# Expert mixture's main loop: two batches per step on tiles of the TensorE array, the second relu moved into the weighting instruction

## What was changed

A step now treats two batches, one of each half of `xT`, and one pair of experts, and there are 8 rounds of 4 steps. The first matmul of each batch uses only the 64 rows of its half (a 64x128 weight, no zero padding), and the two write the two banks of one `ps1` tile. The second matmul is four products of 64x64, one per quarter of the array: batch 0's two experts on the diagonal, batch 1's two experts (whose order is swapped) off it. The third is two products with 64 output columns, one per batch, interleaved after each step instead of four in a row after each batch. ScalarE keeps only the first relu. The second batch norm's scale is multiplied into `w2` and its offset c goes into the expert bias: since relu(z + c) = max(z, -c) + c, VectorE makes max(z, -c) times the weight in one instruction over 128x1024, read from PSUM, and c times `Wo` is added to `bo` by four small matmuls in the gate. `ps2` has one buffer (of two banks) in place of two (of one bank), and the loop is unrolled. The gate loads 43 pieces instead of 23 and prepares the scaled weights, the swapped vectors and the bias.

```diff
+    w1 = m.sb("w1", [P, PAIRS, P])
+    w2 = [m.sb(f"w2{side}", [P, PAIRS, D]) for side in "ab"]
+    low = m.sb("low", [P, PAIRS])
-        LOADS = 23
+        LOADS = 35 + 8
...
+                for i, v in enumerate(SWAPPED):
+                    rows = slice(ROWSV + i * PAIRS, ROWSV + (i + 1) * PAIRS)
+                    for e in range(2):
+                        sp.dma_start(rowsv[rows, (1 - e) * D:(2 - e) * D],
+                                     ffn[v].rearrange("(q e) h -> e q h", e=2)[e]).then_inc(S["loaded"], 16)
...
+                    sp.dma_start(w2[0][side, :, :], w2_rows[k]).then_inc(S["loaded"], 16)
+                    sp.dma_start(w2[1][side, :, :], w2_rows[1 - k]).then_inc(S["loaded"], 16)
+                    for j in range(2):
+                        e = k if j == 0 else 1 - k
+                        for dst, v in ((g2[j][side, :, :], "g2"), (sd2[side, j, :, :], "v2")):
+                            sp.dma_start(dst, ffn[v].rearrange("(q e) k -> e q k", e=2)[e].partition_broadcast(D)).then_inc(S["loaded"], 16)
...
+                nc.scalar.activation(sd2[:, :, :, :], sd2[:, :, :, :], ACT.Sqrt)
...
+                nc.vector.reciprocal(sd2[:, :, :, :], sd2[:, :, :, :])
...
+                dve.wait_ge(S["bias_mm"], 1)
+                nc.vector.tensor_tensor(bo[:, :], bo[:, :], ps_y[0:ROWS, 0, :], ALU.add).then_inc(S["bo_ok"], 1)
 
                 dve.wait_ge(S["l_mm"], 1)
...
                 last.then_inc(S["l_mm"], 1)
+                pe.wait_ge(S["bias_sel"], 2)
+                for q in range(PAIRS):
+                    last = nc.tensor.matmul(ps_y[0:ROWS, 0, :], bias_sel[:, q, :, :].rearrange("p k e -> p (k e)"), wo[:, q, :],
+                                            start=q == 0, stop=q == PAIRS - 1)
+                last.then_inc(S["bias_mm"], 1)
...
-    ps1 = [m.ps(f"ps1{i}", [P, BLK]) for i in range(2)]
-    ps2 = [m.ps(f"ps2{i}", [P, BLK]) for i in range(2)]
+    ps1 = [m.ps(f"ps1{i}", [P, 2, BLK]) for i in range(2)]
+    ps2 = m.ps("ps2", [P, 2, BLK])
...
+            def first(s):
+                r, k, h, q = where(s)
+                if s >= 2:
+                    pe.wait_ge(S["h1_ok"], s - 1)
+                cols = slice(h * SEQ + k * BLK, h * SEQ + (k + 1) * BLK)
+                for a in range(2):
+                    side = slice(a * D, (a + 1) * D)
+                    last = nc.tensor.matmul(ps1[s % 2][:, a, :], w1[side, q, :], xT[side, cols], start=True, stop=True)
+                last.then_inc(S["h1_mm"], 1)
+
+            def second(s):
+                r, k, h, q = where(s)
+                pe.wait_ge(S["h1_ok"], s + 1)
+                if s >= 1:
+                    pe.wait_ge(S["h2w_ok"], s)
+                for a in range(2):
+                    for e in range(2):
+                        into = e if a == 0 else 1 - e
+                        last = nc.tensor.matmul(ps2[into * D:(into + 1) * D, a, :], w2[a][e * D:(e + 1) * D, q, :],
+                                                h1[e * D:(e + 1) * D, s % 2, a, :], start=True, stop=True)
+                last.then_inc(S["h2_mm"], 1)
+
+            def third(s):
+                r, k, h, q = where(s)
+                pe.wait_ge(S["h2w_ok"], s + 1)
+                if q == 0 and r >= 2:
+                    pe.wait_ge(S["o_read"], r - 1)
+                for a in range(2):
+                    last = nc.tensor.matmul(ps_w[r % 2][a * D:(a + 1) * D, :], wo[:, q, :], h2w[:, s % 2, a, :],
+                                            start=q == 0, stop=q == PAIRS - 1)
+                last.then_inc(S["o_mm"], 1)
...
+            for s in range(LAST + 2):
+                if s < LAST:
+                    first(s)
+                if 1 <= s <= LAST:
+                    second(s - 1)
+                if s >= 2:
+                    third(s - 2)
+                if s >= PAIRS + 2 and (s - 2) % PAIRS == 0:
+                    turn((s - 2) // PAIRS - 1)
+            turn(ROUNDS - 1)
...
-                        nc.scalar.activation(h2[:, i % 2, :], ps2[i % 2][:, :], ACT.Relu, bias=fold[:, 1, 1, q:q + 1],
-                                             scale=fold[:, 1, 0, q:q + 1]).then_inc(S["h2_ok"], 1)
...
+            def weigh(s):
+                r, k, h, q = where(s)
+                dve.wait_ge(S["h2_mm"], s + 1)
+                if s >= 2:
+                    dve.wait_ge(S["o_mm"], s - 1)
+                weights = wb[:, q, k * BLK:(k + 1) * BLK].unsqueeze(1).broadcast_to([P, 2, BLK])
+                nc.vector.scalar_tensor_tensor(h2w[:, s % 2, :, :], ps2[:, :, :], low[:, q:q + 1], weights,
+                                               ALU.max, ALU.mult).then_inc(S["h2w_ok"], 1)
...
+            for s in range(LAST):
+                weigh(s)
+                if s >= PAIRS and s % PAIRS == 0:
+                    copy_out(s // PAIRS - 1)
+                if s >= PAIRS and s % PAIRS == 2:
+                    finish(s // PAIRS - 1)
+            copy_out(ROUNDS - 1)
+            finish(ROUNDS - 1)
```

More of the change, by code:

```diff
@@ L1164, in expert_mixture @@
     VEC = ("b1", "g1", "be1", "m1", "v1", "b2", "g2", "be2", "m2", "v2")
+    SWAPPED = VEC[:5]
+    ROWSV = len(VEC) * PAIRS
     xT = m.sb("xT", [P, COLS])
-    w1 = m.sb("w1", [P, 2, PAIRS, P])
-    w2 = m.sb("w2", [P, PAIRS, P])
+    w1 = m.sb("w1", [P, PAIRS, P])
+    w2 = [m.sb(f"w2{side}", [P, PAIRS, D]) for side in "ab"]
     wo = m.sb("wo", [P, PAIRS, D])
@@ L1172, in expert_mixture @@
     br = m.sb("br", [P, E])
[L1173 to L1176, removed]
+    rowsv = m.sb("rowsv", [ROWSV + len(SWAPPED) * PAIRS, P])
+    vec = m.sb("vec", [P, len(VEC) + len(SWAPPED), PAIRS])
+    fold = m.sb("fold", [P, 3, 2, PAIRS])
+    sd = m.sb("sd", [P, 3, PAIRS])
+    g2 = [m.sb(f"g2{side}", [P, PAIRS, D]) for side in "ab"]
+    sd2 = m.sb("sd2", [P, 2, PAIRS, D])
+    low = m.sb("low", [P, PAIRS])
+    bias_sel = m.sb("bias_sel", [P, PAIRS, 3, 32])
     wb = m.sb("wb", [P, PAIRS, SEQ])
@@ L1179, in expert_mixture, with stage @@
     V = {n: i for i, n in enumerate(VEC)}
+    def stage(name, i):
+        return vec[:, len(VEC) + V[name + "1"] if i == 2 else V[name + "12"[i]], :]
     with ExitStack() as stack:
@@ L1197, in expert_mixture @@
         sel16 = pm.sb("sel16", [ROWS, PAIRS, P], BF16)
-        ps_v = pm.ps("ps_v", [P, len(VEC) * PAIRS])
+        ps_v = pm.ps("ps_v", [P, (len(VEC) + len(SWAPPED)) * PAIRS])
         ps_x = [pm.ps(f"ps_x{i}", [P, BLK]) for i in range(2)]
@@ L1203, in expert_mixture @@
         ps_y = pm.ps("ps_y", [P, 8, D])
-        names = ("zeroed", "loaded", "vec_tr", "root_in", "root_out", "x_ok", "xt_mm", "xt_sb", "l_mm", "exp_in", "exp_out",
+        names = ("bo_zeroed", "loaded", "bias_mm", "bias_sel", "bo_ok", "vec_tr", "root_in", "root_out", "x_ok", "xt_mm", "xt_sb", "l_mm", "exp_in", "exp_out",
                  "soft_ok", "wt_mm", "wt_sb", "wb_mm", "wb_sb", "sel_ok", "yb_mm", "yb_sb")
@@ L1218, in _ @@
                     n += 1
+                for i, v in enumerate(SWAPPED):
[3 more added lines that the diff above has]
+                                     ffn[v].rearrange("(q e) h -> e q h", e=2)[e]).then_inc(S["loaded"], 16)
+                        n += 1
                 for k in range(2):
@@ L1223, in _ @@
                 sp.dma_start(wo[:, :, :], ffn["Wo"].rearrange("(q e) h d -> (e h) q d", e=2)).then_inc(S["loaded"], 16)
-                sp.wait_ge(S["zeroed"], 1)
-                for k in range(3):
-                    sp.dma_start(bo[32 * k:32 * k + E, :], ffn["bo"]).then_inc(S["loaded"], 16)
+                w1_rows = ffn["W1"].rearrange("(q e) d h -> e d q h", e=2)
+                w2_rows = ffn["W2"].rearrange("(q e) h k -> e h q k", e=2)
                 for k in range(2):
@@ L1229, in _ @@
                     for e in range(2):
-                        sp.dma_start(w1[side, k, :, e * D:(e + 1) * D], ffn["W1"].rearrange("(q e) d h -> e d q h", e=2)[e]).then_inc(S["loaded"], 16)
-                    sp.dma_start(w2[side, :, side], ffn["W2"].rearrange("(q e) h k -> e h q k", e=2)[k]).then_inc(S["loaded"], 16)
-                assert n + 5 + 6 == LOADS
+                        at = e if k == 0 else 1 - e
+                        sp.dma_start(w1[side, :, at * D:(at + 1) * D], w1_rows[e]).then_inc(S["loaded"], 16)
+                    sp.dma_start(w2[0][side, :, :], w2_rows[k]).then_inc(S["loaded"], 16)
[4 more added lines that the diff above has]
+                            sp.dma_start(dst, ffn[v].rearrange("(q e) k -> e q k", e=2)[e].partition_broadcast(D)).then_inc(S["loaded"], 16)
+                sp.wait_ge(S["bo_zeroed"], 1)
+                for k in range(3):
+                    sp.dma_start(bo[32 * k:32 * k + E, :], ffn["bo"]).then_inc(S["loaded"], 16)
+                assert n + 13 + 8 == LOADS
                 sp.wait_ge(S["loaded"], 16 * LOADS)
@@ L1236, in _ @@
             def _(pool):
-                nc.gpsimd.memset(w1[:, :, :, :], 0.0).then_inc(S["sel_ok"], 1)
```

(135 more changed lines are left out.)

## The program it belongs to

```python
w = jax.nn.softmax(jnp.mean(x, axis=0) @ Wr + br, axis=-1)      # per token, over 8 experts
h = jnp.einsum('bfd,edh->bfeh', x, W1) + b1
h = jax.nn.relu(_bn(h, g1, be1, m1, v1))     # _bn: g*(h-m)*rsqrt(v+1e-3)+b
h = jnp.einsum('bfeh,ehk->bfek', h, W2) + b2
h = jax.nn.relu(_bn(h, g2, be2, m2, v2))
y = jnp.einsum('bfeh,ehd->bfed', h, Wo) + bo
return jnp.einsum('bfed,fe->bfd', y, w)
```

## Baseline

| what | value |
|---|---|
| median of three runs | 2974.61 us (2973.55 to 2979.16) |
| the profiled execution: time, span in the trace | 2973.81 us, 2971.8 us |
| TensorE, VectorE, ScalarE busy in the span | 85%, 29%, 54% |
| gate of the mixture, first instruction to first matmul of the loop | 741.1 to 817.8 us |
| main loop, first matmul to its last instruction (DVE L1465) | 817.8 to 1007.9 us |
| TensorE busy, 860 to 910 us and 910 to 960 us | 46.28 and 46.81 of 50 us, granted clock 1.00 in both |
| ScalarE busy, VectorE busy, 910 to 960 us | 24.88 and 15.98 of 50 us |

### Profiler output for the unedited kernel

How to read it: one execution, slowest core, us unless ns; L and a number is a source line. 1 busy time by engine, 2 the same in 40 slices (tenths; PEclk the granted TensorE clock), 3 DMA queues, 4 the chain that set the end, 5 groups by cost and what they waited for, 6 DMA issues and landing times. The chain is left out here.

```text
span 2971.8 us, 39066 instructions
## 1 busy us (share of the span) xinstructions
PE 2515.9 (85%) x16063; PEld 1038.0 (35%) x16063; DVE 868.0 (29%) x1627; ACT 1599.2 (54%) x2214; POOL 101.2 (3%) x112
## 2 busy tenths in 40 slices
PE   5533746658499799999999999999999999999856
PEld 3323645547333323233233233233233233233222
DVE  5476767667423520000000000000000000000164
ACT  3548575663255455555555555555555555555422
POOL 5300000000100000000000000000000000000010
PEclk9767767678599899999999999999999999999978
DMA  4212101111000000000000000000000000000001
GB/s 48 28 40 57 30 29 30 29 30 58 8 0 0 13 1 1 1 1 1 1 1 1 1 1 1 1 1 1 1 1 1 1 1 1 1 1 1 4 0 28
DMA packets 54492, 33.66 MB, mean 11 GB/s; under 512 B 17934, under 2 KB 52470, under 8 KB 54070
## 3 DMA queue, kind: packets, MB, share of 16 engines
q1 hardware_dynamic: 51254, 26.32, 3.2%
q0 software_dynamic: 3072, 4.98, 1.5%
HBM read 26.83 MB, written 4.46 MB: 11 GB/s over the span
## 5 line engine op out<-in xcount | busy, mean ns | idle before, releaser
L1706 ACT ACTIVATE sigmoid_attention_sig<-sigmoid_attention_ps_s 128x1024 f32<-128x1024 f32 x1024 | 992.5, 1021 | 767.4 <-PE sigmoid_attention_ps_s L1656 767.4
L1669 PE MATMUL sigmoid_attention_acc<-sigmoid_attention_sig,sigmoid_attention_v 128*64 128x512 f32 x4096 | 991.6, 605 | 0.0
L1669 PEld LDWEIGHTS sigmoid_attention_acc<-sigmoid_attention_sig,sigmoid_attention_v 128*64 128x64 f32 x4096 | 248.3, 136 | 504.6 <-issue 342.2
L1656 PE MATMUL sigmoid_attention_ps_s<-sigmoid_attention_y_hi,sigmoid_attention_x_hi 64*128 64x512 f16 x2048 | 393.9, 381 | 0.6 <-ACT sigmoid_attention_sig L1706 0.5
L1656 PE MATMUL sigmoid_attention_ps_s<-sigmoid_attention_y_lo,sigmoid_attention_x_hi 64*128 64x512 f16 x2048 | 388.4, 376 | 0.0
L1656 PE MATMUL sigmoid_attention_ps_s<-sigmoid_attention_y_hi,sigmoid_attention_x_lo 64*128 64x512 f16 x2048 | 388.4, 376 | 0.0
L1656 PEld LDWEIGHTS sigmoid_attention_ps_s<-sigmoid_attention_y_hi,sigmoid_attention_x_hi 64*128 64x128 f16 x2048 | 99.0, 93 | 476.3 <-ACT sigmoid_attention_sig L1706 313.1
L1715 DVE TENSOR_SCALAR sigmoid_attention_y_hi<-sigmoid_attention_ps_p 128x512 f16<-128x512 f32 x64 | 44.3, 692 | 743.7 <-PE sigmoid_attention_ps_p L1631 743.7
L1722 DVE TENSOR_SCALAR sigmoid_attention_v<-sigmoid_attention_ps_p 128x512 f32<-128x512 f32 x64 | 43.8, 690 | 524.9 <-PE sigmoid_attention_ps_p L1637 524.5
L1656 PEld LDWEIGHTS sigmoid_attention_ps_s<-sigmoid_attention_y_hi,sigmoid_attention_x_lo 64*128 64x128 f16 x2048 | 99.7, 94 | 121.2
L1052 PE MATMUL state_space_layers_ps_s<-state_space_layers_u,tate_space_layers_turned 128*64 128x64 f32 x1024 | 47.3, 274 | 104.5 <-DVE state_space_layers_u L934 68.9
(11 more groups left out here) (387 smaller groups left out, 2454.9 us busy)
## 6 DMA issues: line engine op xcount, KB each, us to landing
state_space_layers_toep<-kernel_rows SPq DMA_DIRECT2D x32, 512.0 KB, 5.1
parked_resid<-all_resid SPq DMA_DIRECT2D x1, 2048.0 KB, 6.7
state_space_layers_u<-parked_resid SPq DMA_DIRECT2D x1, 2048.0 KB, 7.7
out_h<-end_turned SPq DMA_DIRECT2D x8, 256.0 KB, 3.1
embed_tokens_rows<-in_rows,embed_tokens_index POOLq DMA_INDIRECT x64, 3.6
expert_mixture_w<-in_L_ffn_W SPq DMA_DIRECT2D x6, 64.0 KB
state_space_layers_w_in<-in_L_attn_Wout SPq DMA_DIRECT2D x8, 32.0 KB, 4.0
tate_space_layers_b_left<-in_L_attn_bout SPq DMA_DIRECT2D x1, 256.0 KB, 4.8
```

The lines of the kernel that those rows point to most:

```text
L1656: last = nc.tensor.matmul(ps_s[u % 2][:, h, :], xs[rows, t * P:(t + 1) * P], ys[rows, n % 2, :], start=part == 0, stop=part == 2)
L1669: last = nc.tensor.matmul(acc[blk % 2][h * D:(h + 1) * D, :], v[:, b % 2, j, 2 * hp + h, :], sig[:, u % RING, h, :], start=j == 0 and hp = ...
L1706: nc.scalar.activation(sig[:, u % RING, :, :], ps_s[u % 2][:, :, :], ACT.Sigmoid, scale=SCALE / (X_UP * Y_UP)).then_inc(sig_ok, 1)
```

## On the chip

The edit saved 2.5% of the run time.

The kernel after takes 2901.86 us (median, 2898.44 to 2905.03; before 2976.74 in the same comparison). The ratio is 0.9749, 95% interval 0.9731 to 0.9767: about 75 us less.

What follows compares the result with a forecast made beforehand. The prediction took the loop to be bound by TensorE: 96 us of steps plus about 6 of turns make 102 us, a gain of 88, less 8 for the gate, net 80. It predicted 2895 us, range 2880 to 2920.

Steps and rivals of the forecast that it cites:

- two batches sharing TensorE's passes: Main loop: two batches share the six f32 passes, 2.6 us, that one batch's three matmuls cost before.
- the 88 us that it gave the loop: Main loop: predicted gain of 88 us, from 190.1 us before to 102 us after.
- the other engines fit under TensorE: Loop step: relus 1.56 us, weighting about 1.3, single-`ps2` cycle about 2.4, all under TensorE's 3.0 us.
- quarters only pair up: Second matmul, rival: costs 0.85 us more per step, kernel 2922 us; no separate chance given.
- no overlap at all: Loop matmuls, rival: neither halves nor quarters overlap, 5.5 us a step, kernel about 2987 us; slower given 0.02.
- 32 steps of 3.0 us: Main loop: two-batch steps of 2.56 + 0.4 us each, 96 us for all 32.
- the turns: Main loop: eight turns of four transposes each, about 6 us in all.
- 0.13 us for each change of tile shape: TensorE in the loop: about 0.13 us charged for each of three shape changes per step.
- 8 were forecast: Gate: total growth of 8 us, set against the loop's gain of 88 us.
- Twenty more DMAs: Gate loads: at about 0.5 us each they move the end of loads from 753.5 to about 763 us.
- 5 us on the square root: Gate: 5 us from the square root waiting for later loads and from the longer root.
- The bias matmuls: Gate: new matmuls ahead of the softmax, costing 2 to 3 us.

## Review

### Why the prediction was right

The forecast was 2895 us with a range of 2880 to 2920; the kernel took 2901.86 us, a ratio of 0.9749 (0.9731 to 0.9767). The mechanism that the forecast rested on, two batches sharing TensorE's passes, is the one that the runs show; some of its terms were off, partly in opposite directions.

**The main cause.** The kernel got about 75 us faster because two batches share TensorE's passes: halves in the first and third product, quarters in the second. TensorE set the pace of the loop before (busy 178.9 of 190.1 us) and sets it after (85.0 of 85.0 us in the steady part), so fewer serial passes turn into time directly. With the new schedule and the folded relu kept but every product put back on the full array, the loop took 172.7 us and the kernel 2964.67; with the sharing the loop takes 109.6 and the kernel 2901.86. The sharing is 63.1 of the 80.5 us that the loop lost.

**What the rest of the loop's gain is.** The other 17.4 us (190.1 to 172.7) come with the remaining parts together: the third product interleaved after each step instead of four in a row, the unrolling, and the second relu folded into the weighting. About half of it can be seen as waits. In the loop before, TensorE waited 9.5 us for VectorE, ahead of third products and of the transposes that turn the output back:

```profile
L1420 PE MATMUL expert_mixture_ps_w<-expert_mixture_h2w,expert_mixture_wo 128*64 128x512 f32 x128 | 58.4, 599 | 6.4 <-DVE expert_mixture_h2w L1472 6.4
...
L1428 PE MATMUL expert_mixture_ps_o<-all_ident,expert_mixture_outT 128*128 128x128 f32 x32 | 5.0, 280 | 3.1 <-DVE expert_mixture_outT L1456 3.1
```

In the loop with the new schedule and every product on the full array it waited 0.8 us, once, at the end. Which part is worth how much was not tested. The prediction put no term of its own on them; it compared the old loop as it stood, idle time included, with an ideal new one, so they are in the 88 us that it gave the loop without being named.

**The second relu is worth next to nothing here.** Folding it takes half of ScalarE's work away (99.5 us busy in the loop before, 46.4 after), but ScalarE did not set the step. With the relu put back on ScalarE and the sharing kept, the step stayed at 3.08 us and the kernel at 2901.78. The prediction did say that the other engines fit under TensorE, with a cycle of about 2.4 us through the single buffer between second product and weighting, and that was right: the weighting starts 1.16 us after the second product and lasts 1.28, 2.44 us together, under the step's 3.09.

**Quarters overlap as halves do.** The trace before had shown only halves side by side. The prediction named the danger that quarters only pair up, with 2922 us; it did not occur: the eight passes of the second product take 1.02 us, where the four of the first product take 1.06. The stronger danger that it named, no overlap at all and 2987 us, did not occur either. What a loop without overlap costs was measured with every product on the full array, where no change of shape is paid: 2964.67 us, only 9.5 us under the kernel before.

**The loop was mis-sized by 7.6 us.** The forecast was 32 steps of 3.0 us and 6 us for the turns (the transposes of the output after each round), 102 us; measured are 109.6. The term that failed is one that was left out, the start and the end of the pipeline: 3.72 us until the first second product begins (829.82 to 833.54) and 6.53 us after the last one has begun (932.87 to 939.40), 10.3 us in all. At the start the granted clock was 0.50 (829.8 to 834.0 us), as in the first 3.2 us of the loop before. Between start and end lie 31 steps of about 3.09 us and turns of 0.59 us each, 99.3 us. Against the forecast that is 10.3 us more for start and end, 3.0 less because one of the 32 steps falls into them, 2.8 more for the longer step, and 2.5 less for the turns, the last of which lies in the end.

The step's excess over its passes, put at 0.13 us for each change of tile shape, was 0.18 on average. That it comes with the change of shape was shown by cutting the first product into quarters too, which took 0.20 us off the step and 5.9 us off the loop. By the Trainium skill, TensorEngine Tiling (Array Packing), Key Properties, a change of tiling mode drains TensorE. The trace agrees, with 1.06 us from first to second product when the shape changes and 0.91 when it does not.

**The gate cost 6.1 us where 8 were forecast.** Twenty more DMAs moved the end of the loads by 9.5 us, as forecast. The forecast put 5 us on the square root behind them, which prepares more scales than before: 2.2 us because the loads would end that much behind the old root, and so 2.8 for the longer work. What waits for the root came 4.1 us later: the first instruction that uses the loads began 3.2 us later (before, the loads had been done 6.7 us before VectorE came to use them), and the longer preparation and root cost only 0.9. The bias matmuls held the softmax back by 1.5 us instead of 2 to 3. The products of the gate's logits took 10.9 us instead of 10.1, which had no term. The two errors, 7.6 us too little for the loop and 1.9 too much for the gate, make 5.7 of the 6.9 us between forecast and measurement; that they partly cancel is luck.

### What to carry to other kernels

If TensorE sets the pace with products that use half of its rows or columns, or multiply padded zeros, put independent halves or quarters side by side, and compute the new step from the passes that remain; the other engines need to fit only under that. Group products of one tile shape, since each change of shape cost about 0.18 us here, and do not forget the fill and drain of a shorter loop: 10 us of 110 in this one. Taking work off an engine that does not set the step need not buy any time: ScalarE lost half of its work in the loop here, 53 us, and putting it back left the kernel's time the same.

### What the runs showed of the hardware

Four f32 products of 64x64 ran at the same time on the four quarters, with two quarters of different rows writing the two halves of one PSUM bank: the four first passes lasted 0.65 us together, where one record of a pass on the full array lasted 0.60 us in the kernel before, and all eight passes took 1.02 us from start to start, where two passes alone take 0.85. TensorE was busy through the whole steady loop, with the array shared, at a granted clock of 1.00. A change between 64x128, 64x64 and 128x64 tiles cost 0.12 to 0.2 us beyond the passes each time, and products of an unchanged shape followed each other with 0.06 us or less of excess.
